# Two projections of a round worked on in turns, one matmul into the bank of each

**Profiler page.** One profiled execution on the slowest core, in us unless ns is written; L12 is line 12 of the kernel. 1 busy time (PEld: TensorE's weight loads), 2 busy tenths in 40 slices (PEclk: granted clock), 3 DMA queues, 4 the chain that ended last, 5 costly groups with the idle time before them and its releaser, 6 DMA issues. The chain is left out here.

```text
span 1708.5 us, 45986 instructions
## 1 busy us (share of the span) xinstructions
PE 1697.7 (99%) x14385; PEld 1385.0 (81%) x14385; DVE 1632.1 (96%) x5814; ACT 1368.4 (80%) x5137; POOL 961.3 (56%) x1513
## 2 busy tenths in 40 slices
PE   9999999999999999999999999999999999999998
PEld 8888888888888888888888888888888888888876
DVE  8999999999999999999999999999999999999998
ACT  8878787788778877888788878887888788877876
POOL 3255556556565565555655655556556555565554
PEclk9999999999999999999999999999999999999999
DMA  7777777778777777778777777787777787777776
GB/s 243 205 214 213 231 236 223 227 217 236 222 220 229 232 218 224 226 214 242 216 228 225 227 230 219 217 240 224 228 219 230 223 230 225 231 219 228 216 219 191
DMA packets 275764, 382.61 MB, mean 224 GB/s; under 512 B 25152, under 2 KB 156480, under 8 KB 275392
## 3 DMA queue, kind: packets, MB, share of 16 engines
q1 hardware_dynamic: 275376, 379.42, 75.8%
q10 hardware_dynamic: 144, 0.26, 0.1%
HBM read 212.86 MB, written 166.72 MB: 222 GB/s over the span
## 5 line engine op out<-in xcount | busy, mean ns | idle before, releaser
L920 ACT ACTIVATE e_sb<-neg_a,neg_max 128x128 f32<-128x128 f32 x2048 | 793.1, 391 | 178.5 <-DVE neg_max L1110 178.5
L1110 DVE CUSTOM_DVE_ANT_0 neg_a<-ps_s,adj_sb 128x128 f32<-128x128 f32 x2048 | 440.7, 287 | 8.1 <-PE ps_s L713 6.3
L578 PE MATMUL ps_w<-xt_hi,w_lo 128*128 128x512 f32 x1012 | 409.3, 404 | 0.0
L579 PE MATMUL ps_w<-xt_lo,w_hi 128*128 128x512 f32 x1012 | 396.3, 392 | 0.0
L920 ACT ACTIVATION_READ_ACCUMULATOR e_sb<-neg_a,neg_max 128x1 f32 x2048 | 388.9, 190 | 0.0
L1166 DVE STREAM_TRANSPOSE e_b<-e_sb 128x1024 f32<-128x1024 f32 x254 | 316.3, 1245 | 27.3 <-DVE e_sb L1156 0.9
L1156 DVE SCALAR_TENSOR_TENSOR e_sb<-e_sb,r_inv 128x1024 f32<-128x1024 f32 x256 | 317.5, 1240 | 7.9 <-DVE r_inv L1150 0.2
L1118 DVE TENSOR_REDUCE neg_min<-neg_a 128x16 f32<-128x2048 f32 x128 | 292.6, 2286 | 4.4
L440 POOL TENSOR_TENSOR o_lo<-o_sb,o_hi 128x512 fp32r<-128x512 f32 x126 | 163.2, 1295 | 214.4 <-ACT o_sb L837 206.1
L581 PE MATMUL ps_w<-xt_hi,w_hi 128*128 128x512 f32 x1012 | 271.2, 390 | 0.0
L578 PEld LDWEIGHTS ps_w<-xt_hi,w_lo 128*128 128x128 f32 x1012 | 189.7, 187 | 57.2 <-issue 12.5
(11 more groups left out here) (137 smaller groups left out, 2779.6 us busy)
## 6 DMA issues: line engine op xcount, KB each, us to landing
blocks<-e_b SPq DMA_DIRECT2D x1016, 128.0 KB, 2.2
e_t<-blocks SPq DMA_DIRECT2D x126, 1024.0 KB, 7.3
x_sb<-x SPq DMA_DIRECT2D x121, 256.0 KB, 4.9
out<-x_sb SPq DMA_DIRECT2D x121, 256.0 KB, 3.4
xt_raw<-xt SPq DMA_DIRECT2D x120, 256.0 KB, 5.0
adj_sb<-adj SPq DMA_DIRECT2D x32, 256.0 KB, 5.2
neg_a<-xt SPq DMA_DIRECT2D x4, 256.0 KB, 4.9
v_sb<-wv SPq DMA_DIRECT2D x4, 256.0 KB, 6.8
```

The costliest lines, as they stand in the source:

```text
L578: pe.matmul(out, lhs_lo(c), rhs_hi(c), start=(c == 0), stop=False)
L579: pe.matmul(out, lhs_hi(c), rhs_lo(c), start=False, stop=False)
L920: last = act.activation(e_sb[:, i, h, :], neg_a[:, i, h, :], ACT.Exp, scale=-1.0, bias=neg_max[:, i, h:h + 1], accum_out=sums[:, i, h:h + 1])
L1110: last = dve.tensor_tensor_reduce(out=neg_a[:, i, h, :], in0=ps_s[h][:, i * NODES:(i + 1) * NODES], in1=adj_sb[:, g % PAIR, i, :], scale=- ...
```

**Old kernel.**

| | before |
|---|---|
| time, median of 3 | 1711.25 us (1710.54 to 1711.36) |
| span of the profiled execution | 1708.5 us |
| PE busy | 1697.7 us (99%) |
| PE weight loads busy | 1385.0 us (81%) |
| DVE busy | 1632.1 us (96%) |
| ACT busy | 1368.4 us (80%) |
| POOL busy | 961.3 us (56%) |
| DMA | 382.61 MB, 224 GB/s |

**Reference program.**

```python
q = split_heads(x @ Wq.T); k = split_heads(x @ Wk.T); v = split_heads(x @ Wv.T)
bias = (adj + adj)[:, None]
a = jnp.einsum('bhnd,bhmd->bhnm', q, k) * 512 ** -0.5 + bias
row_nonzero = jnp.any(a != 0, axis=-1, keepdims=True)
a = jnp.where(row_nonzero, a, -jnp.inf)
p = jax.nn.softmax(a, axis=-1)
p = jnp.where(jnp.isnan(p), 0.0, p)
o = jnp.einsum('bhnm,bhmd->bhnd', p, v)
out = layernorm(x + merge_heads(o) @ Wo.T)
```

**Modification.** In all rounds but the first five and those of the last group, the four projections are taken in pairs (q with k, v with o). The waits of both projections of a pair stand ahead of its first matmul. Then each step issues one matmul into the bank of the first and one into the bank of the second. Each projection has the same 12 matmuls in the same order as before. With `ROWS = 128` there is one part, so a matmul has all 128 rows.

```diff
+ROWS = 128
+TOGETHER = 2
...
+            def operands(kind, g, index, c, rows):
+
+                par, w, cols = g % PAIR, WEIGHT[kind], slice(index * P, (index + 1) * P)
+                if kind in "qk":
+                    return (head_tile(w_hi, kind, index, c)[rows], head_tile(w_lo, kind, index, c)[rows],
+                            xt_hi[rows, par, c, :], xt_lo[rows, par, c, :])
+                if kind == "v":
+                    return (xt_hi[rows, par, c, cols], xt_lo[rows, par, c, cols],
+                            w_hi[rows, w, c, :], w_lo[rows, w, c, :])
+                slot = o_slot(g, c)
+                return o_hi[rows, slot, cols], o_lo[rows, slot, cols], w_hi[rows, w, c, :], w_lo[rows, w, c, :]
+
+            def products_together(products):
+
+
+                parts = P // ROWS
+                for kind, g, index in products:
+                    if kind == "v" and index == 0:
+                        pe.wait_ge(xt_hi_done, CH * (g + 1))
+                        pe.wait_ge(xt_lo_done, CH * g)
+                    if kind == "o" and index == 0:
+                        if g == 0:
+                            pe.wait_ge(wo_hi_done, CH)
+                            pe.wait_ge(wo_lo_done, CH)
+                        pe.wait_ge(o_lo_done, TILES * (g + 1))
+                    wait_bank(USE[kind, g, index])
+                steps = [(c, term) for c in range(CH) for term in "lh"] + [(c, "b") for c in range(CH)]
+                for n, (c, term) in enumerate(steps):
+                    for turn_of in range(parts):
+                        for p, (kind, g, index) in enumerate(products):
+                            part = (p + turn_of) % parts
+                            l_hi, l_lo, r_hi, r_lo = operands(kind, g, index, c, slice(ROWS * part, ROWS * (part + 1)))
+                            done = n == len(steps) - 1 and turn_of == parts - 1
+                            one = pe.matmul(product_bank(kind, g, index)[:, :], l_lo if term == "l" else l_hi,
+                                            r_lo if term == "h" else r_hi, start=(n == 0 and turn_of == 0), stop=done)
+                            if done:
+                                one.then_inc(made[kind], 1)
+
...
-                for kind, g, index in slots(f):
+                todo = slots(f)
+                if len(FIRST_PLAN) <= f < TILES * (GROUPS - 1):
+                    for n in range(0, len(todo), TOGETHER):
+                        products_together(todo[n:n + TOGETHER])
+                    continue
+                for kind, g, index in todo:
```

**Forecast.** The prediction took TensorE to bound the kernel, so its stalls move the end. It summed 1711 us before, 35 us for the early wait and 2 us through ScalarE to 1748 us, 8 times in 10 within 1730 to 1762 us.

**Outcome.** Run time went up by 2.3%.

The kernel with the change takes 1750.43 us, the median of four runs (1749.80 to 1751.15), against 1711.30 us (1710.54 to 1711.57) for the kernel before on the same chip. The ratio is 1.0232 with a 95% interval of 1.0219 to 1.0244: slower by 39.1 us.

What follows compares the result with a forecast made beforehand.

Steps and rivals of the forecast that it cites:

- What bounds the kernel: Where the change acts, TensorE sets the pace, busy 1697.7 of 1708.5 us; whatever it loses in a round moves the end.
- The size of the wait: Ahead of v in 30 rounds (t = 1), waiting for o's low part: 1.17 us each, 35 us in all.
- What the hand-over is made of: Between GpSimd's low part and v: 0.08 us hand-over plus a 0.19 us weight load that can't run ahead.
- No stall in the other odd rounds: In t = 3 rounds the second values' bank is copied at 819.38, needed at 819.85: no wait, by little.
- 2 us through ScalarE: ScalarE meets q 0.4 us later, more in even rounds; its waits should hold that, some tenths may reach VectorE: 2 us.
- The way to the other side: Alternating banks could shorten the 0.227 us matmul pitch; 5% off gives back 64 us, to about 1700 us; chance faster 0.10.

**Why the prediction was right.**

The main cause of the slower kernel is one wait that the pairing put too early. TensorE used to wait for the low part of the attention output, which GpSimd makes in the same round, ahead of o; now it waits for it ahead of v with o. With that wait moved alone, and every matmul left in its old order, the kernel took 1744.4 us against 1710.4 us. With only the 30 pairs that hold this wait taken apart, and the other 208 still interleaved, it took 1712.2 us.

- **What bounds the kernel.** The prediction said that TensorE sets the pace, so that a stall in it moves the end. Right: TensorE's new waits for the low part are 31.6 us in 30 rounds, and with its longer records (9.4 us: some 7.8 us around these waits, 1.6 us in one stretch at a lower clock) they are the whole growth of the profiled span, 40.9 us. The median time grew by 39.1 us. VectorE's wait for scores rose from 6.3 us in 23 waits to 39.1 us in 30: it waited with TensorE and took nothing of the stall away.
- **The size of the wait.** Predicted: v is due 5.62 us after q starts, the low part is ready 0.90 us later, and 0.27 us of hand-over follow, 1.17 us a round and 35 us in all. Measured in one round: v due at 834.30 + 5.62 = 839.92, low part ready at 840.79 (0.87 us later), v started at 841.06 (0.27 us later), and the second matmul came 0.07 us later than the usual 0.227 us: 1.21 us, against 1.24 us by which the round grew. Over the 30 rounds it was a little more than one round shows, 31.6 + 30 x 0.26 = 39 us, an estimate with the 0.26 us of that round for all: in 11 of the 30 TensorE waited longer than the 0.98 us there, up to 1.88 us.
- **What the hand-over is made of: wrong.** The prediction made up the 0.27 us of a 0.08 us signal and a weight load of 0.19 us that can't run ahead. The rows of TensorE's weight loads show another thing: the load begins at 841.02 and the matmul's record 0.04 us behind it, so the load's 0.19 us don't stand ahead of the matmul's record; 0.23 us lie ahead of the load. How much of the load hides in that record, which lasts 0.47 us instead of 0.39 us, isn't shown. And that part changes with how the waits are laid out: from the end of the low part to the start of v it is 0.05 us with the wait moved alone, and 0.15 us with the waits for both banks put ahead of the one for the low part. The term had the right size for a wrong reason, which is luck; what makes up the 0.27 us stays open.
- **No stall in the other odd rounds.** The prediction said that with t = 3 the bank of the second values is copied just in time. Right: the round is 14.14 us against 14.13 us, and all such waits on ScalarE's copy are 0.7 us in 3 waits.
- **2 us through ScalarE: not shown, and the total is in part luck.** The prediction added 35 us for the waits and 2 us for copies of q that come late. In the profiled execution TensorE's waits and records make up the whole growth and leave no room for the second term, and the first, at 35 us against the 39 us of the estimate above, was too small; that the sum of 1748 us came so near to 1750.4 us owes something to both. ScalarE met q 0.55 us later in its round than before (8.57 and 8.02 us from its start), not 0.4 us. It does wait for q, 92.8 us in 113 waits, and VectorE for exponentials 5.9 us in 25. What of it reaches the end can't be told from nothing: with the 30 pairs taken apart the kernel is 1.8 us over the one before, with a ratio of 0.9999 to 1.0018, and with q and k alone interleaved 1.2 us (0.9996 to 1.0015).
- **The way to the other side.** The prediction held it possible that alternating banks shorten the pitch of matmuls, which would have ended near 1700 us. They don't: v and o interleaved take 5.21 us for 23 steps (825.78 to 830.99), 0.227 us each, as one product into one bank did before. Nothing was there to be gained. (The change acts in 119 rounds, not in the 118 of the prediction's sum; 5% of the pitch would be 65 us for its 64.)

The wait falls on v though all that v needs is there. The Trainium skill ("TensorE: Matmul & The Clock Gate", section "Step-by-step: what each phase is for") states that matmuls stay in program order and only weight loads are pulled ahead. The trace agrees on the first: TensorE stood idle for 0.98 us with v's operands ready. On the second, no load was pulled ahead across this wait: v's first weights were loaded at 841.02, behind it.

**What to carry to other kernels.**

When two pieces of work are interleaved on an engine that runs in order, both are due when the earlier one was, and neither ends before the later one did. So write down, for each operand made in the same round, the time at which it is ready beside the time at which it will be asked for: here 0.87 us of missing slack in one round of four, with the restart behind it, became 2% of the kernel. If such a pair must be interleaved, keep the one with the late operand out of it, or put its wait ahead of its own first matmul; the first of these was tried here, the second was not. Interleaving by itself gained nothing, and its cost was too small to measure (q and k alone in turns: -0.04% to +0.15%): it needs a reason in the trace, such as a pitch that depends on the bank.

**What the runs showed of the hardware.**

- **Alternating PSUM banks didn't change the pitch.** One matmul of 128x512 came every 0.227 us, whether 12 in a row went into one bank or each into the other bank. The rows of v and o interleaved, of the changed kernel:

```profile
825.78 0.39 PE L645 MATMUL ps_w<-w_hi,xt_lo 128*128 128x512 f32 x1
826.00 0.39 PE L645 MATMUL ps_w<-w_hi,o_lo 128*128 128x512 f32 x1
...
830.99 0.39 PE L645 MATMUL ps_w<-w_hi,o_hi 128*128 128x512 f32 x1
```

- **The granted clock fell once, behind the longest wait.** It is 1.00, the level of 2.4 GHz, in all four rounds shown, also in the one with the idle 0.98 us. Early in the changed kernel's trace, in the first of the 30 rounds, TensorE waited 1.88 us for the low part. From 85.2 to 88.4 us the clock was 0.50, the level of 1.2 GHz, and the matmuls came every 0.43 us:

```profile
83.55 0.47 PE L645 MATMUL ps_w<-w_hi,xt_lo 128*128 128x512 f32 x1 [1.88 <-POOL o_lo L442]
...
85.80 0.63 PE L645 MATMUL ps_w<-w_hi,xt_lo 128*128 128x512 f32 x1
86.23 0.63 PE L645 MATMUL ps_w<-w_hi,o_lo 128*128 128x512 f32 x1
```

From 85.00 to 88.64 us there are nine steps in 3.64 us, which at 0.227 us each would take 2.04 us: 1.6 us lost. The profiled run took 1751.15 us at a mean clock of 0.997, and the two shortest of the four 1749.8 us at 0.999, so the median may hold part of such a loss. That the wait caused it is argued, not shown: in the same round TensorE waited 1.77 us with the low part's wait put last, and 1.67 us with the wait moved alone, and there the clock stayed at 1.00. Taking banks in turns doesn't explain it, as they alternated in every round and it fell in one. The Trainium skill ("TensorE: Matmul & The Clock Gate", section "A second HAM failure mode: psum-queue depth-cycling") reports a kernel that cycled through banks and whose clock went up and down between the two levels, through small idle times. Here it fell once ahead of the kernel's last microseconds, in which TensorE is idle and the clock falls in both kernels, and the 29 shorter waits, of 0.65 to 1.31 us, left it at 1.00.
- **The time from the producer's end to TensorE's restart isn't fixed.** Behind GpSimd's low part, v's first matmul started after 0.27 us with one bank's wait behind the late one, after 0.15 us with the late one last of all waits, and after 0.05 us in the kernel whose only change is the wait ahead of v, though three other waits stand behind it there. So the order of the waits matters in the first pair, which differs in nothing else, but it isn't the whole rule. The kernels' times, 39.1 and 35.6 us over the kernel before, point the same way for that pair, with intervals that just touch.
